# VectorE's set-up work for the axial layer and the bias tables, split in two and placed earlier in the first image

### What is the reference?

```python
# layer 0, on shifted 8 x 8 windows, 16 heads of 16 channels
qn = q / max(norm(q), 1e-12);  kn = k / max(norm(k), 1e-12)
logits = einsum('bhnd,bhmd->bhnm', qn, kn) * exp(min(logit_scale, LOG100))
bias = (relu(table @ cpb_w1.T + cpb_b1) @ cpb_w2.T)[idx]      # one table for all images
logits = logits + 16 * sigmoid(bias);  masked places -> -inf
o = softmax(logits) @ v;  z = o @ Wo.T + bo
# layer 1, for columns (weights 0) and for rows (weights 1)
q, k, v = split(x @ w_qkv)
out = (q @ k.T * d ** -0.5) @ v;  out = out @ w_out
x = x + L0(gn(x));  x = x + L1(gn(x))                          # gn: group norm, 32 groups
```

### What does the change do?

The remainders of the axial weights are made a function of the set `a`. Image 0's `turn_squares` (the transposition of the squares, the instruction ahead of `sum_heads`) now begins with the remainder of the value bias, those of set 0 and the bias tables. The remainders of set 1 go ahead of image 0's `turn_den`, the first transposition of the softmax denominators, one step later. The wait for `tables_ready` stays in `cap_norms`. Loads, ScalarE's high parts and all other engines' programs are as they were.

```diff
-            def axial_weights_low():
-                for a in range(2):
-                    for t, m in enumerate(("q", "kv", "o")):
-                        dve.wait_ge(w_hi, 5 + 3 * a + t)
-                        src = (stage_qkv[a][:, :, 0:D], stage_qkv[a][:, :, D:3 * D], stage_out[a])[t]
-                        dve.scalar_tensor_tensor(w_l1[a][m][:, 1], src, WS, w_l1[a][m][:, 0], ALU.mult,
-                                                 ALU.subtract).then_inc(w_lo, 1)
+            def axial_weights_low(a):
+                for t, m in enumerate(("q", "kv", "o")):
+                    dve.wait_ge(w_hi, 5 + 3 * a + t)
+                    src = (stage_qkv[a][:, :, 0:D], stage_qkv[a][:, :, D:3 * D], stage_out[a])[t]
+                    dve.scalar_tensor_tensor(w_l1[a][m][:, 1], src, WS, w_l1[a][m][:, 0], ALU.mult,
+                                             ALU.subtract).then_inc(w_lo, 1)
...
             def turn_squares(img):
 
+                if is_first(img):
+                    bias_low()
+                    axial_weights_low(0)
+                    bias_tables()
                 reach(dve, qk_squared, img)
...
             def cap_norms(img):
 
                 if is_first(img):
-                    bias_low()
-                    axial_weights_low()
-                    bias_tables()
                     dve.wait_ge(tables_ready, 1)
                 reach(dve, rnorm_done, img)
...
             def turn_den(img):
 
+                if is_first(img):
+                    axial_weights_low(1)
+                    dve.wait_ge(w_lo, 10)
                 reach(dve, den_done, img)
```

### What does the profiler show before the change?

How to read it: one execution, slowest core, us unless ns; L and a number is a source line. 1 busy time by engine, 2 the same in 40 slices (tenths; PEclk the granted TensorE clock), 3 DMA queues, 4 the chain that set the end, 5 groups by cost and what they waited for, 6 DMA issues and landing times.

```text
span 933.0 us, 46002 instructions
## 1 busy us (share of the span) xinstructions
PE 845.5 (91%) x20128; PEld 663.0 (71%) x20128; DVE 723.9 (78%) x1557; ACT 661.1 (71%) x1106; POOL 486.3 (52%) x361
## 2 busy tenths in 40 slices
PE   3356899999999999999999999999999999999765
PEld 2244667777777787787777777778777777786554
DVE  3666788988888888889888888888888888886421
ACT  2235677877787777778778877777877887777541
POOL 5023565565556556555655655655555566555420
PEclk9877999999999999999999999999999999999977
DMA  6100234334433433444444343344444433333443
GB/s 172 43 11 4 46 72 81 76 78 89 91 82 79 90 80 78 82 90 90 88 89 89 75 85 79 78 88 83 88 91 88 90 77 76 78 72 74 90 83 80
DMA packets 334158, 74.04 MB, mean 79 GB/s; under 512 B 282356, under 2 KB 333446, under 8 KB 333958
## 3 DMA queue, kind: packets, MB, share of 16 engines
q1 hardware_dynamic: 333958, 71.11, 37.0%
HBM read 12.31 MB, written 8.40 MB: 22 GB/s over the span
## 4 chain that ended last, share of the span: by engine, by line
PE 81%; SPq 7%; DVE 4%; issue 3%; ACT 2%; DMA 2%; POOL 1%; POOLq 0%; DVEq 0%; ACTq 0%
PE ps L454 22%; PE ps L547 16%; PE ps L606 9%; PE ps L594 6%; PE ps L578 6%; PE ps L475 4%; SPq L404 4%; PE ps L595 3%; PE ps L501 3%; PE ps L511 3%; PE ps L492 3%; SPq L396 2%; PE ps L640 2%; PE ps L630 1%; PE ps L619 1%
## 5 line engine op out<-in xcount | busy, mean ns | idle before, releaser
L909 POOL TENSOR_TENSOR kv<-kv,kv 128x1024 f16<-128x1024 f32 x64 | 136.9, 2139 | 98.9 <-ACT kv L717 96.2
L765 ACT ACTIVATE probs<-probs 128x1024 f32<-128x1024 f32 x64 | 67.8, 1059 | 101.1 <-DVE probs L1154 98.7
L594 PEld LDWEIGHTS ps<-q,gram_wide 128*128 128x128 f16 x2048 | 107.5, 96 | 14.2 <-issue 6.7
L594 PE MATMUL ps<-q,gram_wide 128*128 128x32 f16 x2048 | 111.3, 177 | 5.9 <-DMA gram_wide<-gram 5.0
L914 POOL TENSOR_TENSOR stat<-stat,small 128x2 f32<-128x2 f32 x64 | 43.0, 689 | 136.8 <-DVE stat L1068 136.8
L1094 DVE SCALAR_TENSOR_TENSOR gram<-ps,small,gram 128x512 f16<-128x512 f32 x128 | 94.6, 795 | 23.9 <-ACT gram L734 21.0
L595 PE MATMUL ps<-q,gram_wide 128*128 128x16 f16 x2048 | 110.7, 170 | 0.0
L595 PEld LDWEIGHTS ps<-q,gram_wide 128*128 128x128 f16 x2048 | 106.1, 97 | 0.4
L454 PE MATMUL ps<-xn,w_q 128*128 128x256 f16 x768 | 98.4, 280 | 4.5 <-POOL xn L909 4.5
L734 ACT ACTIVATE gram<-ps,small 128x512 f16<-128x512 f32 x128 | 95.3, 816 | 8.6 <-PE ps L578 8.5
L909 POOL TENSOR_TENSOR xn<-xn,xn 128x512 f16<-128x512 f32 x64 | 74.6, 1165 | 49.2 <-ACT xn L754 49.2
(11 more groups left out here) (120 smaller groups left out, 1927.4 us busy)
## 6 DMA issues: line engine op xcount, KB each, us to landing
gram_wide<-gram SPq DMA_DIRECT2D x256, 128.0 KB, 3.2
v_wide<-kv SPq DMA_DIRECT2D x512, 32.0 KB
x_in<-x SPq DMA_DIRECT2D x32, 128.0 KB, 2.4
x_in<-x SPq DMA_DIRECT2D x64, 64.0 KB, 2.3
out<-y_out SPq DMA_DIRECT2D x32, 128.0 KB, 1.9
out<-y_out SPq DMA_DIRECT2D x64, 64.0 KB, 2.0
probs<-L_conv_w_qkv SPq DMA_DIRECT2D x1, 768.0 KB, 5.3
x<-L_conv_w_qkv SPq DMA_DIRECT2D x1, 768.0 KB, 6.9
```

What stands on the lines that cost most here:

```text
L594: pe.matmul(dst.rearrange("p (t i) -> p t i", t=2), high, q1[a][:, :, cols], start=True, stop=False)
L765: act.activation(part, part, ACT.Exp).then_inc(probs_ready[g], 1)
L909: return pool.tensor_tensor(dst, whole, high, ALU.subtract)
```

### What were the times without the change?

| | |
|---|---|
| median of 3 runs | 937.96 us (935.17 to 937.98) |
| the profiled execution | 934.75 us, span 933.0 us |
| TensorE (PE) busy | 845.5 us, 91% of the span |
| VectorE (DVE) busy | 723.9 us, 78% |
| ScalarE (ACT) busy | 661.1 us, 71% |
| GpSimd (POOL) busy | 486.3 us, 52% |
| chain of waits that ended last | PE 81%, SyncE's DMA issue 7%, DVE 4% |
| mean granted TensorE clock | 0.964 of full speed |

### What happened to the run time?

Faster: a run takes 0.7% less time than it did.

The changed kernel took 929.85 us (median of 5 runs, 927.5 to 931.36) against 937.96 us before (5 runs, 933.68 to 939.75). The ratio is 0.993 with a 95% interval from 0.991 to 0.9951, which is 4.6 to 8.4 us less; the two medians lie 8.1 us apart. The profiled execution took 931.36 us, its span was 929.6 us.

A forecast was written before the change was run, and what follows sets the result against it. The prediction took image 0's engine chain to bound the filling, and TensorE the steps from about 110 us. Head norms 8.4 - 2.0 = 6.4 us earlier gave 937.96 - 6.4 = 931.6; it predicted 931.4 us, 928.0 to 934.5.

The forecast's parts named there:

- its own sum: Whole kernel: the time before less the lead at image 0's head norms, 937.96 - 6.4 = 931.6 us; the stated prediction was 931.4.
- The work lies on the chain in the filling of the pipeline: Image 0, before its head norms: all 8.4 us between ready reciprocals (36.17) and norms (44.61) are VectorE's own work on the path.
- push the squares back by about 2.0 us: Image 0's squares, ready at 33.00 us, are transposed at 35.0, behind tables running from about 30.6; lead 8.4 - 2.0 = 6.4 us.
- From the turn of the squares to the reciprocals 3.17 us: Image 0: this stretch keeps its earlier length, 36.17 - 33.00, so the head norms come at about 38.2 us.
- fit the wait ahead of the softmax denominators: VectorE before 58.65 us: 2.34 us of remainders go into 2.50 us of waiting and cost at most 0.1 us or so.
- Everything later moves up by the same lead: After image 0's head norms: everything hangs on this chain and should come 6.4 us earlier.
- a microsecond either way from TensorE's clock: Filling of the pipeline: TensorE's shorter pause may shift its granted clock, moving the time by a microsecond either way.
- The rival, a worse rhythm of the steady steps: Steady part: 0.3 us more in each of some 30 steps gives back 9 us, time about 941; chance of slower 0.03.

### Why was the prediction right, and where a term was too small?

The main cause is the one forecast. In the kernel before, VectorE did 9.1 us of set-up work (4.7 us of weight remainders, 4.4 us of bias tables) between image 0's sums of squares and its head norms, while TensorE stood still for 14.6 us; with that work placed elsewhere the head norms come 6.1 and 7.4 us earlier in two traces, counted from the start of the image's group norm, and the kernel takes 0.993 of its time before (0.991 to 0.9951), 6.6 us less; the medians, 937.96 and 929.85, lie 8.1 us apart. The forecast was 6.4 us at the head norms and 931.4 us, though its own sum gave 931.6; the missing 0.2 has no reason in it.

- *The work lies on the chain in the filling of the pipeline.* Right. VectorE works in program order: before, the reciprocals were ready at 36.17 us and used at 44.61. With only the remainders moved the norms came 5.3 us earlier and the kernel took 0.9912 of its time before (0.9887 to 0.9937), with only the tables moved 2.6 us earlier and 0.995 (0.9928 to 0.9973).
- *The tables can't begin before the rows that a DMA gathers for them have landed, and push the squares back by about 2.0 us.* Right in kind: forecast was a start at 30.6 us, measured were 29.95 and 28.91 us, 1.8 us after SyncE had issued the last load where the forecast had 2.3. The squares, ready at 31.71 and 32.29 us, were turned (transposed on VectorE) at 34.41 and 33.36, 2.7 and 1.1 us late; counted from the group norm that is 2.2 and 0.9 us later than in the kernel before. The two traces lie on either side of the forecast because SyncE began to issue the loads at 22.61 us in one and at 21.59 in the other, so that the forecast 2.0 lies between them is partly luck. With the rows left out of the sum and their wait put later, the tables began at 27.61, the norms came another 0.7 to 1.9 us earlier than in the two traces of the change, and the kernel took 926.39 us. The last load's issue to the tables' start was 2.1 us in the chain. The Trainium skill's page "DMA: Bandwidth & Descriptors" (section "Anatomy of one DMA — SWDGE (gpsimd) path") puts the fixed part of one DMA, for another issuing engine, at about 2.0 us and most of it at the end, in the receipt of the write; these 2.1 us for 28.2 KB are near it, and no trace here shows which part of them is the receipt.
- *From the turn of the squares to the reciprocals 3.17 us.* Right: 34.41 to 37.58 (37.32 + 0.26) is 3.17.
- *The remainders of set 1, the second of the two axial weight sets, fit the wait ahead of the softmax denominators.* Right: of 2.50 us of waiting 0.23 were left, so nothing was delayed. But this place is not needed: with set 1 ahead of the squares too, where VectorE otherwise waited for the table rows, the kernel took 929.94 us.
- *What the forecast's sum left untold is which half pays.* The tables are the longest single piece of what is moved, 4.4 us, yet to move them on top of the remainders brought only 0.8 to 2.1 us at the head norms (15.40 us after the group norm's start with the remainders alone, 14.57 and 13.32 with the whole change), and nothing that the time shows (929.84 and 929.85 us). Ahead of the squares the tables wait for their rows and delay the squares by 2.7 and 1.1 us, and behind the sums they covered 0.77 us in which VectorE now waits for ScalarE's reciprocals. In the first trace that leaves 0.9 us of their 4.4, and 0.8 were measured.
- *Everything later moves up by the same lead, with a microsecond either way from TensorE's clock.* Borne out for the changed kernel: its time, 4.6 to 8.4 us less, agrees with the 6.1 and 7.4 us at its head norms. In four edited forms of it the medians gained 2.5 to 4.1 us more than the head norms did (8.7 against 5.3 us with the remainders alone), and what lies behind that is open. The microsecond was too small, and this is the term that the forecast had wrong. From image 0's to image 4's denominators the same work took 100.04 and 102.43 us in two executions of the kernel before and 100.81 and 99.56 us in two of the changed one, with TensorE busy 82.16, 84.43, 83.14 and 81.68 us: a spread of 2.4 us between two executions of the one kernel and of 1.3 us between two of the other. The granted clock in those stretches was 0.89, 0.87, 0.87 and 0.89 of full speed, a mix of its two levels, 2.4 and 1.2 GHz. From image 0's denominators to image 31's the two executions of the kernel before differ by 6.0 us. The Trainium skill's page "TensorE: Matmul & The Clock Gate" (section "What's actually happening") says that the slow matmuls of one and the same kernel vary from run to run; the traces agree, the same twelve matmuls of image 0's projections took 2.76 and 2.68 us before and 2.26 and 2.63 us after.
- *The rival, a worse rhythm of the steady steps.* It did not come: between images 5 and 15 a step took 25.68 us before and 25.69 us after.

In the first profiled execution of the changed kernel 3 us of the lead were lost at image 16, when TensorE stood for 2.0 us with no cause in the records and then ran twelve matmuls in 2.74 instead of 1.48 us. In a second execution of the same kernel they followed without that pause, and the lead over the first trace of the kernel before stayed between 7.7 and 8.6 us from image 0 to image 31. A second execution of the kernel before had a pause of 1.55 us at the same place. So the pause is not a consequence of the change. What made TensorE stand is open. A kernel with such events is read by several executions, or by the part of the trace ahead of them.

### What carries over to other kernels?

Set-up work that an engine does in program order between two links of the first tile's chain costs its full length; put it where that engine waits anyway, and look first for when its inputs land. A long piece whose data come late can be worth little to move: it is the idle time with the inputs present that counts, not the length of the piece. To read a gain of half a per cent, compare the position of one event in the trace, counted from an event that the change does not touch, and not the spans of two single executions.

### What did the runs show of the hardware?

- TensorE can stand for 2 us in the steady part with nothing in the records that it waits for, and then run its matmuls at about half speed (twelve in 2.74 instead of 1.48 us; the granted clock was 0.69 in the 5.2 us behind the pause): 3 us of 930, in one of the two profiled executions of the changed kernel. In one of the two of the kernel before it stood for 1.55 us at the same place and then ran at full speed.
- The filling of the pipeline, where TensorE is busy for only some 82 of 100 us, took 100.04 and 102.43 us in two executions of the kernel before, and 100.81 and 99.56 us in two of the changed one, in step with TensorE's own busy time.
- Sixteen loads of 28.2 KB took SyncE 5.51 us to issue, more than twice the 2.1 us that the last of them took to land. Of the 7.3 us from the first issue to the start of the bias tables 5.2 passed before the last load was issued.
